# Adding the heads' expert coefficients with accumulating DMAs from GpSimd in place of VectorE, and transposing them one step later

## The diff under test

For each tile VectorE writes the picks of heads 0 and 2 straight into the two halves of coef. GpSimd then adds the picks of heads 1 and 3, which stay in pair, by one accumulating DMA for each half (128 x 1,024 float32, 512 KB). Ahead of each DMA stands a small GpSimd operation. VectorE's correction of one element (add_rest) is made in the picks of head 3, ahead of the second DMA. TensorE makes the transposes of a tile one step later, between the transposes of h and the similarities, and waits there for the DMAs; VectorE's weights stand behind the second pair sums.

```diff
+                def add_heads(t, half, go, done):
+                    n = 2 * half + 1
+                    if half == 0:
+                        pool.wait_ge(q["picked_ready"], PH * t + n + 1)
+                    else:
+                        pool.wait_ge(q["rest_ready"], t + 1)
+                    if late(t, 1):
+                        pool.wait_ge(go, t)
+                    pool.tensor_tensor(add_gate[:, half:half + 1], mhalf[:, :], minus_one[:, :],
+                                       ALU.mult).then_inc(go, 1)
+                    pool.dma_start(coef[:, half, :], pair[:, n, :, :].rearrange("p a b -> p (a b)"),
+                                   accum_op=ALU.add).then_inc(done, 16)
...
+                    if has(0):
+                        add_heads(tile_at(j, u, 0)[0], 0, q["low_go"], q["low_done"])
+                        add_heads(tile_at(j, u, 0)[0], 1, q["high_go"], q["high_done"])
...
+                    if n == 1 and late(t, 1):
+                        dve.wait_ge(q["low_done"], 16 * t)
+                    if n == 3 and late(t, 1):
+                        dve.wait_ge(q["high_done"], 16 * t)
                     dve.tensor_tensor(pair[:, n, :, :],
...
-                    dve.scalar_tensor_tensor(pair[:, n, :, :].rearrange("p a b -> p (a b)"),
+                    dst = pair[:, n, :, :].rearrange("p a b -> p (a b)")
+                    if n % 2 == 0:
+                        if late(t, 1):
+                            dve.wait_ge(q["coefT_ps"], t)
+                        dst = coef[:, n // 2, :]
+                    dve.scalar_tensor_tensor(dst,
...
-                def add_heads(t, j, u, n):
-                    dve.wait_ge(q["picked_ready"], PH * t + n + 2)
-                    if n and not isinstance(t, int):
-                        dve.wait_ge(q["sims_ready"], t + 2)
-                    a, b, done = (n, n + 1, q["half_ready"] if n else q["coef_ready"])
-                    dve.tensor_tensor(coef[:, n // 2, :], pair[:, a, :, :].rearrange("p a b -> p (a b)"),
-                                      pair[:, b, :, :].rearrange("p a b -> p (a b)"), ALU.add).then_inc(done, 1)
...
                 def add_rest(t, j, u):
-                    dve.wait_ge(q["half_ready"], t + 1)
                     dve.wait_ge(q["sum_ready"], t + 1)
-                    dve.scalar_tensor_tensor(coef[:, 1, NE - 1:NE], coef[:, 1, NE - 1:NE], picked_sum[:, 0:1],
-                                             heads_one[:, :], ALU.subtract, ALU.add).then_inc(q["coef_ready"], 1)
+                    dve.scalar_tensor_tensor(pair[:, PH - 1, XR - 1, NK - 1:NK], pair[:, PH - 1, XR - 1, NK - 1:NK],
+                                             picked_sum[:, 0:1],
+                                             heads_one[:, :], ALU.subtract, ALU.add).then_inc(q["rest_ready"], 1)
...
# VectorE's step
-                    if has(-1):
-                        weights(*prv)
-                    if best_due:
                         top_pairs(dve, *now)
                     if has(0):
                         pair_sums(*now, 0)
...
                         pair_sums(*now, 1)
                     if has(1) and late(nxt[0], 2):
                         split_hfT(*nxt)
+                    if has(-1):
+                        weights(*prv)
                     if has(0):
                         normaliser(*now)
...
                         pick(*now, 2)
-                        add_heads(*now, 0)
                         pick(*now, 3)
                         rest_of(*now)
-                        add_heads(*now, 2)
                         add_rest(*now)
...
# TensorE's transposes and step
-                        pe.wait_ge(q["coef_ready"], 2 * t + half + 1)
+                        pe.wait_ge(q["high_done" if half else "low_done"], 16 * (t + 1))
...
-                    if has(-1) and has(0):
+                    if has(-1):
                         mlp_out(*prv)
                     front = has(1) and late(nxt[0], 1)
                     if front:
                         transpose_h(*nxt)
                     if has(-1):
+                        transpose_coef(*prv, has(0))
+                    if front:
+                        similarities(*nxt)
+                    if has(-1):
                         experts_out(*prv)
                     if front:
-                        similarities(*nxt)
                         experts(*nxt)
                         gate_up(*nxt)
-                    if has(0) and not has(1):
-                        mlp_out(*now)
-                    if has(0):
-                        transpose_coef(*now, has(1))
```

More of the change, by code:

```diff
@@ L192, in vit_tower @@
                    "rz_ready pair_ready exp_ready epair_ready picked_ready act_ready hid_ready "
-                   "coef_ready half_ready sum_ready coefT_ps wT_ready out_ps res_ready "
+                   "coef_ready sum_ready low_done high_done low_go high_go rest_ready coefT_ps wT_ready out_ps res_ready "
                    "const_ready neg_mean_ready shift_ready stored0 stored1").split()
@@ L1026, in vit_tower @@
             shift = sbb("shift", [128, 1])
+            add_gate = sbb("add_gate", [128, 2])
             coef = sbb("coef", [128, 2, NE])
```

## The program it belongs to

```python
def _L0_ffn_ref(hidden_states, Wg, bg, Wu, bu, Wd, bd, Wq, keys, down_embed, up_embed):
    NEXP, NKEYS, H, KPH = 1024, 64, 4, 8
    q = (hidden_states @ Wq).reshape(b, t, 2, H, RET // 2)
    sim = jnp.einsum('btphn,hkpn->pbthk', q, keys)
    sc, ix = jax.lax.top_k(sim, KPH)
    all_sc = (sx[..., :, None] + sy[..., None, :]).reshape(b, t, H, KPH * KPH)
    all_ix = (ixx[..., :, None] * NKEYS + ixy[..., None, :]).reshape(b, t, H, KPH * KPH)
    scores, pk = jax.lax.top_k(all_sc, KPH)
    idx = jnp.take_along_axis(all_ix, pk, axis=-1)
    w = jnp.einsum('btd,bthkd->bthk', hidden_states, down_embed[idx])
    w = jax.nn.silu(w) * jax.nn.softmax(scores, axis=-1)
    experts_states = jnp.einsum('bthk,bthkd->btd', w, up_embed[idx])
    mlp = jax.nn.silu(hidden_states @ Wg + bg) * (hidden_states @ Wu + bu) @ Wd + bd
    return mlp + experts_states
# h = tokens(x) (64, 37, 256); h = h + attention(layernorm(h)); h = h + ffn(layernorm(h))
```

## Where the time went without the edit

| | value |
|---|---|
| profiled execution | 708.74 us, span 707.0 us |
| TensorE busy | 672.1 us (95%) |
| VectorE busy | 612.9 us (87%) |
| ScalarE busy | 440.2 us (62%) |
| GpSimd busy | 251.1 us (36%) |
| VectorE L1150, coef<-pair, x38 | 46.3 us, mean 1218 ns |
| VectorE L1139, pick, x76 | 95.5 us, mean 1274 ns |
| TensorE L1364, coefficient transposes | 5% of the span in the chain that ended last |

### Its profile

How to read it: one execution, slowest core, us unless ns; L and a number is a source line. 1 busy time by engine, 2 the same in 40 slices (tenths; PEclk the granted TensorE clock), 3 DMA queues, 4 the chain that set the end, 5 groups by cost and what they waited for, 6 DMA issues and landing times.

```text
span 707.0 us, 17455 instructions
## 1 busy us (share of the span) xinstructions
PE 672.1 (95%) x6552; PEld 602.9 (85%) x6552; DVE 612.9 (87%) x1211; ACT 440.2 (62%) x878; POOL 251.1 (36%) x391
## 2 busy tenths in 40 slices
PE   4699999999999998889999999999999999999986
PEld 3678888888888886779999999999999999999974
DVE  2667888888888885489999999999999999999995
ACT  1335535354453533388777977777887777887771
POOL 1255665666666564032122222122222112222000
PEclk9879999999999999999999999999999999999999
DMA  9481131221212101000000000000000000000000
GB/s 254 145 324 57 46 94 52 84 85 51 91 47 89 52 7 30 8 18 16 2 15 16 16 16 15 10 4 15 15 15 15 15 0 15 15 15 10 7 9 5
DMA packets 17747, 31.72 MB, mean 45 GB/s; under 512 B 2902, under 2 KB 11008, under 8 KB 17008
## 3 DMA queue, kind: packets, MB, share of 16 engines
q1 hardware_dynamic: 17008, 31.07, 13.7%
q10 hardware_dynamic: 704, 0.19, 0.2%
HBM read 26.38 MB, written 4.85 MB: 44 GB/s over the span
## 4 chain that ended last, share of the span: by engine, by line
PE 55%; DVE 2%; issue 0%; POOL 0%; DVEq 0%; POOLq 0%
PE ps_s L201 18%; PE ps_o L1373 9%; PE ps_yl L201 9%; PE ps_o L1354 9%; PE ps_s L1364 5%; PE ps_x L208 1%; PE ps_x L209 1%; PE ps_x L210 1%; DVE pair L1139 1%; PE ps_x L1328 1%; DVE coef L1150 0%; DVE pair L1131 0%; DVE wT L1170 0%; DVE hid L1187 0%; DVE act_a L1179 0%
## 5 line engine op out<-in xcount | busy, mean ns | idle before, releaser
L1072 POOL TENSOR_TENSOR hxb<-hx,bd 128x256 f32<-128x256 f32 x19 | 15.8, 836 | 244.4 <-DVE res L1195 244.4
L495 POOL TENSOR_TENSOR diag<-nident,mx 112x448 bf16<-112x448 f32 x88 | 85.3, 991 | 35.1 <-DVE mx L587 35.1
L1139 DVE SCALAR_TENSOR_TENSOR pair<-pair,best,epair 128x1024 f32<-128x1024 f32 x76 | 95.5, 1274 | 0.0
L1131 DVE TENSOR_TENSOR pair<-sims 128x1024 f32<-128x1024 f32 x76 | 91.6, 1226 | 4.1 <-POOL heads_one L1064 3.5
L1288 ACT ACTIVATE epair<-epair,rz 128x1024 f32<-128x1024 f32 x76 | 87.4, 1150 | 3.8 <-DVE rz L1125 1.1
L1284 ACT ACTIVATE epair<-pair,neg_m 128x1024 f32<-128x1024 f32 x76 | 86.7, 1141 | 0.0
L753 ACT ACTIVATE kT<-ps_x,bk 128x112 f32<-128x112 f32 x44 | 13.2, 350 | 102.6 <-PE ps_x L898 102.6
L1354 PE MATMUL ps_o<-wd,hid 128*128 128x256 f32 x304 | 70.3, 385 | 5.5 <-DVE hid L1187 5.5
L201 PEld LDWEIGHTS ps_yl<-hfT,down 128*128 128x128 f32 x608 | 71.3, 193 | 2.4 <-issue 0.7
L201 PE MATMUL ps_yl<-hfT,down 128*128 128x128 f32 x608 | 71.5, 276 | 0.5 <-issue 0.5
L201 PE MATMUL ps_s<-hfT,wu 128*128 128x128 f32 x608 | 71.0, 275 | 0.0
(11 more groups left out here) (139 smaller groups left out, 1462.5 us busy)
## 6 DMA issues: line engine op xcount, KB each, us to landing
xT<-in_xT SPq DMA_DIRECT2D x22, 336.0 KB, 4.5
xin<-in_x SPq DMA_DIRECT2D x22, 336.0 KB, 4.8
hx<-h_dram SPq DMA_DIRECT2D x19, 128.0 KB, 2.1
h_dram<-h SPq DMA_DIRECT2D x21, 111.0 KB
out<-res SPq DMA_DIRECT2D x18, 128.0 KB, 1.9
down<-in_down SPq DMA_DIRECT2D x1, 1024.0 KB, 7.9
wg<-in_wg SPq DMA_DIRECT2D x1, 1024.0 KB, 9.9
wu<-in_wu SPq DMA_DIRECT2D x1, 1024.0 KB, 9.8
```

Source lines behind the costliest of these rows:

```text
L495: pool.tensor_tensor(diag[0:C, heads, :], nident[:, :].unsqueeze(1).to_broadcast([C, HB, C]), mx[:, heads].unsqueeze(2).to_broadcast([C, H ...
L1131: dve.tensor_tensor(pair[:, n, :, :], sims[:, u, 0, n, 0:XR].unsqueeze(2).to_broadcast([128, XR, NK]), sims[:, u, 1, n, :].unsqueeze(1).to ...
L1139: dve.scalar_tensor_tensor(pair[:, n, :, :].rearrange("p a b -> p (a b)"), pair[:, n, :, :].rearrange("p a b -> p (a b)"), best[:, n, T8 - ...
```

## Timing with the edit

Slower: a run takes 3.0% more time than it did.

The kernel after took 730.66 us (729.9 to 731.59, 4 runs) against 709.5 us (709.06 to 711.26): a ratio of 1.0298, 95% interval 1.0279 to 1.0316, so it is slower by 21 us. The profiled execution spans 729.0 us, before 707.0.

The account below looks back on a forecast made before the run. It took a loop through GpSimd, the DMA and VectorE, 22.0 us against a 21.14 us step, as the bound: 15 us over about 17 steps plus 4 us at the end gave 728 us, range 707 to 762.

Parts of the forecast that it names:

- the freed 2.4 us of VectorE: Second stage's steady steps: removing two coefficient additions, 1.22 us each, gains at most the few tenths TensorE still waits.
- a loop through the DMA: Second stage: GpSimd operation, accumulating transfer, transposes and weights hold up VectorE's next picks; 22.0 us, 0.9 more per step.
- the loop's route: Second stage: from the transfer through half the transposes to the weights, behind which VectorE does the next tile's picks; 14.5 us without GpSimd and DMA.
- 5.4 us from two plain loads: Transfer of 512 KB, estimated from loads of 336 KB (4.5 us) and 1,024 KB (7.9 us).
- 2.5 us more for reading what is added to: Accumulating transfer also reads its target: 512 KB more at the slope of the two loads, 2.5 us.
- loops of 20.6 and 23.1 us: Loop in a steady step without and with the accumulation's read; 20.6 lies just inside the 21.14 us step.
- their middle: Loop length chosen between the two estimates: 22.0 us, 0.9 us for each of about 17 steps, 15 us.
- 0.7 was added: GpSimd's small operation ahead of the transfer, counted in the loop at 0.71 us.
- forecast 4: Kernel's end: last tile waits for a transfer of 5.4 us or more and the small operation instead of two additions; 4 us.

## Afterwards

### Why the prediction was right in its size and wrong in its route

The main cause of the 21 us: the transfer of the high half stands in a loop with TensorE and VectorE, it takes 6.5 us from issue to landing since the low half's transfer is issued 0.8 us ahead of it and moves first, and with it the loop is 22.0 us where TensorE's work is 21.1. With the low transfer cut from 512 KB to 64 KB (7/8 of head 1's picks left out), everything else as in the kernel after, the high half landed after 4.9 us, the step was 21.2 us, and the kernel took 716.2 us in place of 730.7. Of the 22.0 us by which the profiled execution grew, the loop is 15.5, the last tile 5.0, and 1.5 lie ahead of the first tile, where the cause stays open.

- That the freed 2.4 us of VectorE are worth next to nothing, because TensorE is as full, was right: VectorE's busy time fell from 98.02 to 84.70 us of 100, and no run with less work on VectorE came under the time of before.
- That a loop through the DMA would set the step, about 22.0 us in place of 21.1 for some 17 steps, 15 us in all, was right in size: 21.96 us in the step read, and 15.5 us over 18 steps.
- The step that failed is the loop's route. The prediction closed it through VectorE's order, weights first and then everything up to the correction. The runs showed that it closes one station later: transposes, similarities, the product with the experts' outputs, and VectorE's `result` (it adds the product to the tile's output), which stands ahead of the picks of the next tile. The transfer, the transposes and the weights are in both; what the prediction left out is that the product follows them and that the result holds up VectorE. The two routes differ by only the 0.27 us that VectorE waits ahead of the result: the forecast one is 21.8 us, also above 21.1. That they lie so close is luck, and it is why the number came out. With the weights moved behind 1.5 us of other work on VectorE, the kernel still took 731.9 us and the wait ahead of the result became 1.6 us. With the result moved behind the activation act_a as well, the wait for the DMA was gone, but the weights had become so late that TensorE waited for them, and the kernel took 728.8 us.
- The transfer was mis-sized in its parts. The prediction had 5.4 us from two plain loads, and 2.5 us more for reading what is added to, which gave loops of 20.6 and 23.1 us; it took 22.0 as their middle, which is 21.85. That leaves about 6.8 us for the transfer. Measured is 4.5 us for one accumulating transfer of 512 KB by itself, less than the 5.4, and 6.5 for the high half behind the low one; GpSimd's part was 0.3 us, where 0.7 was added. The prediction did not see that two transfers issued together share the DMA engines: the 2.0 us above the 4.5 are from the neighbour. What part of the 4.5 the accumulation has is not shown, as no plain transfer of this size was run. That 6.8 came near to 6.5 is luck too.
- It did not see the price of the order: with the two additions kept on VectorE and no DMA, the new order alone took 720.7 us against 710.2, by a loop of 21.55 us from VectorE's hfT_lo, which the similarities need, through similarities, product and result back to hfT_lo. In the kernel after that loop is shorter by the two additions, and with the same order and a small low transfer the step was 21.2 us. So it is at most a small part of the 21 us (the 18 steps of that last kernel took 2.4 us more than before), but the order can't be had for nothing while the additions stay on VectorE.
- The last tile cost 5.0 us, forecast 4. Of that, 3.35 us are the way from act_a to the second half of the transposes (9.94 us before, 13.29 after), and 1.7 us is TensorE at a lower clock: its last product took 3.72 us before and 5.41 after. The granted clock from 720 to 726 us is 0.72, between the two levels of 1.2 and 2.4 GHz, where before it was 1.00 in the last product; ahead of it TensorE had waited 1.66 us for the transfer and 1.31 for the weights. The last product before, then the rows after:

```profile
700.28 3.72 PE L1373 MATMUL ps_o<-up,wT 128*128 128x256 f32 x16 [1.31 <-DVE wT L1170]
```

```profile
718.21 1.09 PE L1379 MATMUL ps_s<-ident,coef 128*128 128x128 f32 x8 [1.66 <-DMA coef<-pair]
719.34 1.22 DVE L1188 SCALAR_TENSOR_TENSOR wT<-silu,ps_s 128x1024 f32<-128x1024 f32 x1 [6.80 <-PE ps_s L1379]
...
720.61 5.41 PE L1388 MATMUL ps_o<-up,wT 128*128 128x256 f32 x16 [1.31 <-DVE wT L1188]
```

What stays open: whether an order exists in which both transfers keep their size and the step falls back to 21.1 us. The two attempts at it moved waits and did not remove them. The low transfer issued earlier by itself was not tried: its picks were done at 579.9 us, GpSimd issued it at 582.28, after 1.2 us more of other work and a small operation of 1.25 us.

### What to carry to other kernels

Before work is moved from an engine to a DMA, follow the data until the loop closes, through every engine's program order (that of the issuing engine too) and not only the first consumer, and sum it with the transfer's latency; if the sum is above the bound engine's own work, the freed time is worth nothing. Two transfers issued together are to be costed as one queue: the later one, which often closes the loop, pays for the earlier. When two candidate loops differ by tenths of a microsecond, a repair of one only uncovers the other.

### What the runs showed of the hardware

An accumulating transfer of 512 KB between tiles in SBUF landed 4.5 us after its issue on GpSimd when alone, 4.9 behind one of 64 KB, 6.5 behind one of 512 KB issued 0.8 us before, and 5.7 behind one of 512 KB issued 1.6 us before. From 582 to 591 us the two transfers of the kernel after keep the DMA engines at work in an unbroken row of slices:

```profile
DMA  0000000689969949949879929977993100000000
GB/s 0 0 0 0 0 0 0 127 164 291 164 127 291 200 91 291 200 91 291 146 146 291 291 55 237 291 146 146 291 218 73 0 0 0 0 0 0 0 0 0
```

24 of the 40 slices of 0.225 us carry data, 5.4 us for 1,024 KB, or 2.7 us for each half.

The Trainium skill, "DMA: Bandwidth & Descriptors", section "Rules for kernel authors", says that transfers to disjoint halves of the partitions serialize because each spreads over all 16 DMA engines. The halves here are halves of the columns, but the trace agrees: the later one pays 2.0 us for the earlier. The same page, section "Anatomy of one DMA", gives about 2.0 us and bytes over 436 GB/s for a DMA from GpSimd; that is an estimate of 3.2 us for 512 KB, where this case measured 4.5 for an accumulating one, and the measurement decides.

GpSimd's operation on 128 x 1 elements took 1.25 us ahead of the low transfer, beside VectorE's picks (0.19 in the kernel with the result moved, where it began while VectorE waited), 0.49 ahead of the high one, and 0.18 in the last tile ahead of the high one. VectorE's picks did not slow beside the transfers, 1276 ns against 1274 before.
